# Another order of the phases of a step: where the attention probabilities are turned, and where their copies stand

## The chip, the cores and the metric

The kernel runs on one core of a Trainium2 chip. The metric is the device time of one execution in microseconds, taken as the median of several runs. Profiles are of one execution.

## The reference

A decoder of six layers works on `x` (4 batches of 256 rows by 128 columns) with a context of 4 x 256 rows by 64 columns. Three small attention blocks with one head follow it. Cut to what matters here:

```
for l in range(6):
    tn = ln(t, norm_g, norm_b)
    t = mha(tn, tn, sa_kv, sa_q, sa_ow, sa_ob, self_mask) + t
    tn = ln(t, norm_g, norm_b)
    t = mha(src, tn, ca_kv, ca_q, ca_ow, ca_ob, cross_mask) + t
    tn = ln(t, pre_g, pre_b)
    t = t + relu(tn @ ff_w1 + ff_b1) @ ff_w2 + ff_b2
# mha: 16 heads of 64; softmax(q k^T / 8, masked) v, then the output weights
```

## The kernel before, in words

**Steps.** The work of the decoder is cut into steps. A step belongs to one pair of heads of one batch element: 32 pairs of self-attention (`SELF`) and 32 of cross-attention make the 64 steps (`STEPS`) of a layer. Layer-steps 0 to 31 are self steps, 32 to 63 cross steps. The loop over layers (`Fori`) runs over steps 8 to 71, so that one body holds the end of one layer and the first 8 steps of the next. Ahead of it stands a short warm-up segment of steps 64 to 71, behind it a last segment, and behind that the stages of the three small blocks. All five engines run the same list of steps, each with its own order written out by hand in a function `steps`, and they meet in semaphores only.

**What a pair passes through.** For a pair s:

- queries (TensorE, L514): the pair's queries, and keys in self steps, go to `q_ps`, one bank for all pairs. ScalarE copies them to `q_hi` (take_q, L789), VectorE then writes the rest `q_lo` (take_q, L913). The queries of pair s+4 are made in step s, and wait until `q_lo` of pair s+3 is written.
- scores (TensorE, L493): 12 matmuls into two of three banks. They wait for `q_lo`, and for the exps of earlier pairs that free the banks.
- shift (VectorE, L889): scores plus mask and the row minimum, one call for each head j of the pair, two instructions each.
- exps (ScalarE, L768): two exps for each head, with the row sum.
- invert (VectorE, L902): reciprocal of the row sum of one head. It waits for that head's exps.
- scale_probs (GpSimd, L1146): the probabilities times the reciprocal.
- pair_turn (TensorE, L537): 8 transposes of a head's 64-row pieces, for both heads, into two banks of `turned`. It waits for GpSimd, and for both copies of the turned halves of the pair before.
- take_turned: ScalarE copies one bank to `probsT` (L779), VectorE the other (L908).
- pair_values (TensorE, L554): 8 matmuls of `probsT` with the values, into the bank `proj`. It waits for both copies, and for all fillers up to that step to be taken out of `proj`.
- take_att (ScalarE, L784): `proj` to `attT`.
- output (TensorE, L575): 4 matmuls of `attT` with the output weights, added up over 8 pairs in `out_ps`.

**Fillers.** Into 44 of the 64 steps a planner (`place`, L86) puts one further piece of TensorE work that uses the bank `proj` as well: a transposed normed row block (`norm_...`, L606), a part of the values (`v`, L615), the folded weights (`fold_q` L619, `fold_o` L624), the MLP (`mlp_up` L639, `mlp_down` L644). A filler waits until the attention result of two steps before is out of `proj` (`att_taken`), and the filler before it too. ScalarE or VectorE takes its result. In the last segment the empty steps 34 to 50 hold `context` fillers (L629, L631). The steps without a filler in a body are 24, 25, 26, 28, 29, 32, 33, 34, 36 to 42, 47, 48, 50, 66 and 71.

**Order in a step s.**

- TensorE (L727): scores of s+1, filler, queries of s+4, output of s-2, turn of s, values of s-1.
- ScalarE (L846): attT of s-2, filler, exps of s+1 (both heads), q_hi of s+4, turned half of s.
- VectorE (L1060): shift of s+1 head 0, filler (v, fold_q, mlp_down), shift head 1, normalise, invert head 0, residual add, turned half of s, invert head 1, moments, q_lo of s+4, aggregate and epsilon, splits of weights (`split_v` in steps 27 to 30, `split_qk` in 34, 37, ..., 55, `split_up` in 22 and 23).
- GpSimd (L1205): bias add, split of the normed rows, scale_probs of s+1, root.
- SyncE only loads the next layer's weights, at three places of a layer.

Residual adds with their statistics (L1002, L972, L978, L983) stand in steps 9, 17, 25, ..., 65 and in the four mlp_down steps.

Of the kernel before, what the change touches and what calls it, by code (L numbers as in the profile page):

```python
# [42 lines left out]
STEPS = 2 * SELF  # L43
LEAD = 4
# [230 lines left out]
def decoder_kernel(nc, t, out):  # L275
    ctx = ExitStack()
    with ctx:
# [214 lines left out]
        def _(pe):  # L492
# [233 lines left out]

            def steps(seg, final=False):  # L727
                for s in seg.steps:
                    if not (final and s >= STEPS - 1):
                        pair_scores(seg, s + 1)  # L730
                    if s in seg.plan:
                        filler(seg, seg.plan[s], weights_of(seg, s, seg.plan[s]), atts=values_before(seg, s, final))
                    if not (final and s >= STEPS - LEAD):
                        queries(seg, s + LEAD)
                    if not (final and s > STEPS + 1) and not (seg.plan is WARM and s < STEPS + 2):
                        output(seg, s - 2)
                    if not (final and s >= STEPS):
                        pair_turn(seg, s, 0)
                        pair_turn(seg, s, 1)
                    if not (final and s > STEPS) and not (seg.plan is WARM and s == STEPS):  # L740
                        pair_values(seg, s - 1)
                    for e in behind(s) if final else []:
                        stage(*e)
# [23 lines left out]
        def _(act):  # L767
# [16 lines left out]
            def take_att(seg, s):  # L784

                act.wait_ge(att_ready, seg.pair(s) + 1)
                nc.scalar.activation(attT[:, s % 2, :], att[:, 0:S], ACT.Copy).then_inc(att_taken, 1)  # L787
# [58 lines left out]
            def steps(seg, final=False):  # L846
                for s in seg.steps:
                    if s > seg.steps[0] and not (final and s > STEPS + 1) and not (seg.plan is WARM and s == STEPS + 1):
                        take_att(seg, s - 2)
                    heads = not (final and s >= STEPS - 1)  # L850
                    f = seg.plan.get(s, ("",))
                    if f[0] and f[0] not in RESIDUAL + ("v",):
                        take(seg.filler(f), f, seg.layer, turns=seg.turn(f) if f[0].startswith("norm") else 0)
                    if heads:
                        exps(seg, s + 1, 0)
                        exps(seg, s + 1, 1)
                    if not (final and s >= STEPS - LEAD):
                        take_q(seg, s + LEAD)
                    if not (final and s >= STEPS):
                        take_turned(seg, s)  # L860
                    for e in behind(s) if final else []:
                        stage(*e)
                if not final:
                    take_att(seg, seg.steps[-1] - 1)
# [4 lines left out]
            seg = warm_segment()  # L869
# [18 lines left out]
        def _(dve):  # L888
# [171 lines left out]
            def steps(seg, final=False):  # L1060
                for s in seg.steps:
                    heads = not (final and s >= STEPS - 1)
                    turns = not (final and s >= STEPS)
                    if heads:
                        shift(seg, s + 1, 0)
                    filled, f = seg.plan.get(s, ("",)), seg.residual_at.get(s)
# [12 lines left out]
                        invert(seg, s + 1, 0)  # L1079
                    if f and f[0] != "mlp_down":  # L1080
                        summed = add(seg, f)
                    if turns:
                        take_turned(seg, s)
                    if heads:
                        invert(seg, s + 1, 1)
                    normed = f in seg.normed
                    if normed:
                        dve.wait_ge(*summed)
                        moments(f[1])
                    if not (final and s >= STEPS - LEAD):  # L1090
                        take_q(seg, s + LEAD)
                    if normed:
                        aggregate(f[1], seg.norm_of(f))
                        add_eps(f[1], seg.norm_of(f))
# [176 lines left out]
```

## Time and profile before

| | us |
|---|---|
| median of 3 runs | 1927.15 |
| lowest, highest | 1922.92, 1928.17 |
| the profiled execution's own time | 1923.94 |
| span of its trace | 1922.1 |
| matmuls busy (TensorE) | 1710.1 |
| VectorE busy | 1455.7 |
| ScalarE busy | 1313.6 |
| GpSimd busy | 925.3 |

The span runs from the first to the last instruction, so 1.8 us of the execution lie around it. Busy is the sum of an engine's time in instructions, and TensorE's mean granted clock over the span was 0.983 of full speed. In the rows further down PE is TensorE's matmuls, PEld its weight loads, DVE VectorE, ACT ScalarE and POOL GpSimd; x is a number of instructions, and what stands in brackets is how long the engine was idle before a row and what ended it. "issue" is idle time for which no wait is seen.

### The profile page before, as it was taken

How to read it: one execution, taken by the hardware profiler on the slowest of the kernel's cores; microseconds unless marked ns; L12 is line 12 of the kernel's file. 1: busy time of each engine (PE TensorE's matmuls, PEld its weight loads, DVE VectorE, ACT ScalarE, POOL GpSimd, SP SyncE). 2: the span in 40 equal slices, each digit the busy share in tenths (PEclk: the TensorE clock that was granted, in tenths of full speed). 3: DMA queues.
4: the chain of work that ended last, by engine and by line, in shares of the span. 5: the costliest groups of instructions: out<-in, count | busy, mean ns of one | idle time of the engine just before them, and what ended most of it. 6: DMA issues, size and time to landing. Idle time of an engine off the chain costs nothing.

```text
span 1922.1 us, 59091 instructions
## 1 busy us (share of the span) xinstructions
PE 1710.1 (89%) x18680; PEld 1334.1 (69%) x18680; DVE 1455.7 (76%) x5605; ACT 1313.6 (68%) x4530; POOL 925.3 (48%) x1933
## 2 busy tenths in 40 slices
PE   4898899899988999998989988989898999999986
PEld 3676677677667777666777667767676777777764
DVE  5778877778887778877777887768887778876754
ACT  2676776667777666777767777667677767777752
POOL 2444555444555444555544455544455545444522
PEclk7999999999999999999999999999999999999997
DMA  6100100000010010010010010010010000000000
GB/s 170 35 2 2 48 2 2 23 29 2 14 35 2 2 50 2 2 47 2 2 50 3 2 47 2 2 50 2 2 47 2 2 15 2 2 2 2 2 2 11
DMA packets 52979, 34.69 MB, mean 18 GB/s; under 512 B 21552, under 2 KB 50096, under 8 KB 51888
## 3 DMA queue, kind: packets, MB, share of 16 engines
q1 hardware_dynamic: 52656, 30.64, 5.9%
q8 instruction: 171, 2.80, 0.6%
q14 instruction: 152, 1.25, 0.2%
HBM read 30.11 MB, written 0.52 MB: 16 GB/s over the span
## 4 chain that ended last, share of the span: by engine, by line
PE 41%; ACT 24%; DVE 17%; issue 16%; POOL 1%; DVEq 0%; DMA 0%; ACTq 0%; SPq 0%; POOLq 0%
ACT probs L774 15%; PE proj L571 8%; PE scores L509 7%; DVE scores L896 7%; PE turned L549 5%; PE q_ps L534 5%; PE out_ps L590 4%; ACT q_hi L793 3%; ACT probsT L782 3%; PE proj L615 3%; PE proj L644 3%; PE proj L639 2%; DVE min_u L896 2%; ACT attT L787 2%; PE proj L606 1%
## 5 line engine op out<-in xcount | busy, mean ns | idle before, releaser
L1151 POOL TENSOR_SCALAR probs<-probs,row_inv 128x256 f32<-128x256 f32 x1536 | 712.0, 480 | 800.6 <-DVE row_inv L906 798.9
L774 ACT ACTIVATE probs<-scores,min_u 128x256 f32<-128x256 f32 x1536 | 708.3, 474 | 367.2 <-DVE min_u L896 367.0
L896 DVE CUSTOM_DVE_ANT_0 scores<-scores,neg_self 128x256 f32<-128x256 f32 x768 | 306.7, 451 | 35.8 <-PE scores L509 26.8
L896 DVE CUSTOM_DVE_ANT_0 scores<-scores,neg_cross 128x256 f32<-128x256 f32 x768 | 303.9, 454 | 24.0 <-PE scores L509 19.4
L774 ACT ACTIVATION_READ_ACCUMULATOR probs<-scores,min_u 128x1 f32 x1536 | 314.5, 205 | 0.0
L911 DVE COPY probsT<-turned 128x512 f32<-128x512 f32 x384 | 260.5, 678 | 32.6 <-PE turned L549 28.3
L549 PE MATMUL turned<-ident,probs 64*128 64x64 f32 x6144 | 274.7, 229 | 0.0
L917 DVE TENSOR_TENSOR q_lo<-q_ps,q_hi 128x256 fp32r<-128x256 f32 (+1 forms) x384 | 213.4, 556 | 75.1 <-ACT q_hi L793 58.0
L906 DVE RECIPROCAL row_inv<-row_sum 128x2 f32<-128x2 f32 x768 | 125.7, 164 | 184.3 <-ACT probs L774 174.4
L549 PEld LDWEIGHTS turned<-ident,probs 64*128 64x128 f32 x6144 | 222.1, 139 | 46.6 <-issue 0.7
L782 ACT ACTIVATE probsT<-turned 128x512 f32<-128x512 f32 x384 | 237.2, 618 | 1.6 <-PE turned L549 1.6
L896 DVE DVE_READ_ACCUMULATOR2_ANT min_u<- 128x1 f32 x1536 | 216.8, 141 | 0.0
L571 PE MATMUL proj<-probsT,v 128*64 128x256 f32 x1536 | 208.2, 392 | 1.0 <-DVE v L961 1.0
L571 PE MATMUL proj<-probsT,src 128*64 128x256 f32 x1536 | 208.2, 392 | 0.0
L793 ACT ACTIVATE q_hi<-q_ps 128x256 fp32r<-128x256 f32 (+1 forms) x384 | 192.2, 500 | 8.1 <-PE q_ps L534 8.1
L787 ACT ACTIVATE attT<-proj 128x256 f32<-128x256 f32 x384 | 158.3, 412 | 3.1 <-PE proj L571 3.1
L509 PE MATMUL scores<-q_hi 64*128 64x256 f32 x768 | 129.9, 334 | 18.6 <-issue 15.7
L509 PEld LDWEIGHTS scores<-q_hi 64*128 64x128 f32 x768 | 73.1, 187 | 93.0 <-ACT probs L774 47.8
L534 PE MATMUL q_ps<-tn_hi,qk_hi 128*128 128x256 f32 x384 | 119.4, 311 | 18.5 <-DVE q_lo L917 13.7
L509 PE MATMUL scores<-src_hi,q_hi 64*128 64x256 f32 x768 | 127.9, 329 | 2.0 <-ACT probs L774 1.9
L509 PEld LDWEIGHTS scores<-src_hi,q_hi 64*128 64x128 f32 x768 | 71.8, 183 | 77.2 <-issue 52.7
L571 PEld LDWEIGHTS proj<-probsT,v 128*64 128x64 f32 x1536 | 93.5, 136 | 41.6 <-issue 1.1
(182 smaller groups left out, 3308.7 us busy)
## 6 DMA issues: line engine op xcount, KB each, us to landing
w_qkv<-in_sa_kv SPq DMA_DIRECT2D x6, 1024.0 KB, 5.8
w_qkv<-in_sa_q SPq DMA_DIRECT2D x6, 512.0 KB, 3.8
w_o<-in_sa_ow SPq DMA_DIRECT2D x6, 512.0 KB, 4.2
cw<-in_ca_qT SPq DMA_DIRECT2D x6, 512.0 KB, 6.3
cw<-in_ca_ow SPq DMA_DIRECT2D x6, 512.0 KB, 7.2
cw<-in_ca_kvT SPq DMA_DIRECT2D x24, 128.0 KB, 4.4
w_up<-in_ff_w SPq DMA_DIRECT2D x6, 256.0 KB, 2.8
w_down<-in_ff_w SPq DMA_DIRECT2D x6, 256.0 KB, 3.1
```

The costliest lines, as they stand in the source:

```text
L509: mm = nc.tensor.matmul(scores[:, score_bank(s, j), r, :], q[half, s % 4, 0, rows_at], keys, start=(i == 0), stop=(i == 2))
L534: mm = nc.tensor.matmul(q_ps[:, j, :], w, tn[:, b, :], start=(i == 0), stop=(i == 2))
L549: mm = nc.tensor.transpose(turned_half(h)[:, j, k, r, :], probs[half, 2 * (s % 2) + j, r, k * P:(k + 1) * P], ident[half, half])
L571: mm = nc.tensor.matmul(att[j * D:(j + 1) * D, 0:S], val, probsT[:, 2 * (s % 2) + j, k, :], start=(k == 0), stop=(k == RT - 1))
L774: e = nc.scalar.activation(probs[:, slot, r, :], scores[:, score_bank(s, j), r, :], ACT.Exp, bias=min_u[:, slot, r:r + 1], scale=-1.0, acc ...
L782: nc.scalar.activation(probsT_half(s, 1), whole_half(1), ACT.Copy).then_inc(turned_taken[1], 1)
L787: nc.scalar.activation(attT[:, s % 2, :], att[:, 0:S], ACT.Copy).then_inc(att_taken, 1)
L793: nc.scalar.activation(q_hi[:, s % 4, 0:n, :], q_ps[:, 0:n, :], ACT.Copy).then_inc(q_hi_taken, 1)
L896: d = nc.vector.tensor_tensor_reduce(out=scores[:, score_bank(s, j), r, :], in0=scores[:, score_bank(s, j), r, :], in1=neg_cross[:, b, :] ...
L911: nc.vector.tensor_copy(probsT_half(s, 0), whole_half(0)).then_inc(turned_taken[0], 1)
L917: nc.vector.tensor_tensor(q_lo[:, s % 4, 0:n, :], q_ps[:, 0:n, :], q_hi[:, s % 4, 0:n, :].bitcast(F32), ALU.subtract).then_inc(q_taken, 1)
L1151: g = nc.gpsimd.tensor_scalar(probs[:, slot, r, :], probs[:, slot, r, :], row_inv[:, slot, r:r + 1], 1.0, ALU.mult, ALU.mult)
```

## The change

TensorE's step becomes: turn of s-1 (both heads), scores of s+1, filler, queries, output, values of s-1. The turn of a pair thus runs at the head of the next step, right behind the values of the pair before. ScalarE's step becomes: attT of s-2, turned half of s-1, filler, exps head 0, q_hi, exps head 1. VectorE's step becomes: turned half of s-1, shift head 0, filler, shift head 1, normalise, invert head 0, add, q_lo, moments, invert head 1, aggregate and the rest. No instruction's shape changes, and GpSimd's and SyncE's programs stay.

```diff
--- before.py
+++ after.py
@@ -726,6 +726,10 @@
 
             def steps(seg, final=False):
                 for s in seg.steps:
+                    valued = not (final and s > STEPS) and not (seg.plan is WARM and s == STEPS)
+                    if valued:
+                        pair_turn(seg, s - 1, 0)
+                        pair_turn(seg, s - 1, 1)
                     if not (final and s >= STEPS - 1):
                         pair_scores(seg, s + 1)
                     if s in seg.plan:
@@ -734,10 +738,7 @@
                         queries(seg, s + LEAD)
                     if not (final and s > STEPS + 1) and not (seg.plan is WARM and s < STEPS + 2):
                         output(seg, s - 2)
-                    if not (final and s >= STEPS):
-                        pair_turn(seg, s, 0)
-                        pair_turn(seg, s, 1)
-                    if not (final and s > STEPS) and not (seg.plan is WARM and s == STEPS):
+                    if valued:
                         pair_values(seg, s - 1)
                     for e in behind(s) if final else []:
                         stage(*e)
@@ -847,17 +848,18 @@
                 for s in seg.steps:
                     if s > seg.steps[0] and not (final and s > STEPS + 1) and not (seg.plan is WARM and s == STEPS + 1):
                         take_att(seg, s - 2)
+                    if not (final and s > STEPS) and not (seg.plan is WARM and s == STEPS):
+                        take_turned(seg, s - 1)
                     heads = not (final and s >= STEPS - 1)
                     f = seg.plan.get(s, ("",))
                     if f[0] and f[0] not in RESIDUAL + ("v",):
                         take(seg.filler(f), f, seg.layer, turns=seg.turn(f) if f[0].startswith("norm") else 0)
                     if heads:
                         exps(seg, s + 1, 0)
-                        exps(seg, s + 1, 1)
                     if not (final and s >= STEPS - LEAD):
                         take_q(seg, s + LEAD)
-                    if not (final and s >= STEPS):
-                        take_turned(seg, s)
+                    if heads:
+                        exps(seg, s + 1, 1)
                     for e in behind(s) if final else []:
                         stage(*e)
                 if not final:
@@ -1060,7 +1062,8 @@
             def steps(seg, final=False):
                 for s in seg.steps:
                     heads = not (final and s >= STEPS - 1)
-                    turns = not (final and s >= STEPS)
+                    if not (final and s > STEPS) and not (seg.plan is WARM and s == STEPS):
+                        take_turned(seg, s - 1)
                     if heads:
                         shift(seg, s + 1, 0)
                     filled, f = seg.plan.get(s, ("",)), seg.residual_at.get(s)
@@ -1079,16 +1082,14 @@
                         invert(seg, s + 1, 0)
                     if f and f[0] != "mlp_down":
                         summed = add(seg, f)
-                    if turns:
-                        take_turned(seg, s)
-                    if heads:
-                        invert(seg, s + 1, 1)
+                    if not (final and s >= STEPS - LEAD):
+                        take_q(seg, s + LEAD)
                     normed = f in seg.normed
                     if normed:
                         dve.wait_ge(*summed)
                         moments(f[1])
-                    if not (final and s >= STEPS - LEAD):
-                        take_q(seg, s + LEAD)
+                    if heads:
+                        invert(seg, s + 1, 1)
                     if normed:
                         aggregate(f[1], seg.norm_of(f))
                         add_eps(f[1], seg.norm_of(f))
```

## Rows read from the trace of the kernel before

**Rows 1.** The page: engines over the span, then ScalarE's copy to q_hi.
```profile
PE 1710.1 (89%) x18680; PEld 1334.1 (69%) x18680; DVE 1455.7 (76%) x5605; ACT 1313.6 (68%) x4530; POOL 925.3 (48%) x1933
...
L793 ACT ACTIVATE q_hi<-q_ps 128x256 fp32r<-128x256 f32 (+1 forms) x384 | 192.2, 500 | 8.1 <-PE q_ps L534 8.1
```

**Rows 2.** Groups of matmuls, 78 to 1840 us: busy us, mean ns | idle before, releasers.
```profile
L571 PE MATMUL proj<-probsT,src 128*64 128x256 f32 x1520 | 206.1, 392 | 0.0
...
L509 PE MATMUL scores<-q_hi 64*128 64x256 f32 x732 | 122.9, 332 | 16.9 <-issue 15.7 <-ACT probs L774 1.2
...
L534 PE MATMUL q_ps<-tn_hi,c_hi 128*128 128x256 f32 x192 | 68.8, 358 | 24.9 <-DVE q_lo L917 24.2
...
L606 PE MATMUL proj<-ident,z 128*128 128x128 f32 x138 | 30.6, 304 | 38.7 <-ACT attT L787 35.8 <-issue 2.9
```

**Rows 3.** Windows: us, then busy (x) of PE, PEld, DVE, ACT, POOL; PEclk, DMA share, GB/s.
```profile
78.00:1840.00 1762.00, 1606.46 (x17976) 1253.13 (x17975) 1369.43 (x5291) 1249.49 (x4334) 881.42 (x1849) 1.00 0.05 15
681.75:760.32 78.57, 74.19 (x792) 58.42 (x792) 61.42 (x220) 53.89 (x180) 36.18 (x76) 0.98 0.07 23
760.32:840.83 80.51, 72.45 (x852) 54.98 (x851) 67.52 (x268) 58.84 (x213) 41.49 (x88) 1.00 0.12 29
840.83:860.75 19.92, 17.80 (x204) 14.22 (x202) 13.62 (x53) 14.53 (x54) 10.26 (x22) 1.00 0.01 1
860.75:877.10 16.35, 14.75 (x177) 11.00 (x176) 14.52 (x65) 11.37 (x42) 9.83 (x21) 1.00 0.01 3
877.10:982.96 105.86, 94.51 (x1049) 74.83 (x1050) 78.92 (x307) 73.87 (x254) 53.20 (x111) 1.00 0.04 9
```

**Rows 4.** The chain of waits, one cross step without filler: start, us, what.
```profile
825.99 0.62 PE q_ps L534 x3
826.61 0.45 PE out_ps L590 x4
827.05 0.65 PE turned L549 x16
827.70 1.01 PE proj L571 x8
828.71 0.94 PE scores L509 x12
```

**Rows 5.** Timeline of VectorE and ScalarE, same step and the one before.
```profile
821.47 0.37 DVE L929 CAST qk_hi<-w_qkv 128x256 fp32r<-128x256 f32 x1
...
822.38 0.42 DVE L896 CUSTOM_DVE_ANT_0 scores<-scores,neg_cross 128x256 f32<-128x256 f32 x1
...
823.27 0.47 ACT L774 ACTIVATE probs<-scores,min_u 128x256 f32<-128x256 f32 x1 [1.42 <-DVE min_u L896]
...
824.18 0.47 ACT L774 ACTIVATE probs<-scores,min_u 128x256 f32<-128x256 f32 x1
...
824.40 0.67 DVE L911 COPY probsT<-turned 128x512 f32<-128x512 f32 x1
...
824.99 0.21 ACT L774 ACTIVATION_READ_ACCUMULATOR probs<-scores,min_u 128x1 f32 x1
...
825.08 0.39 ACT L793 ACTIVATE q_hi<-q_ps 128x256 fp32r<-128x256 f32 x1
...
825.34 0.62 ACT L782 ACTIVATE probsT<-turned 128x512 f32<-128x512 f32 x1
...
825.85 0.42 DVE L896 CUSTOM_DVE_ANT_0 scores<-scores,neg_cross 128x256 f32<-128x256 f32 x1
```

**Rows 6.** Timeline: a filler's start behind attT, and two takers of fillers.
```profile
601.75 0.40 ACT L787 ACTIVATE attT<-proj 128x256 f32<-128x256 f32 x1
...
602.26 0.19 PEld L615 LDWEIGHTS proj<-v_hi,tn_hi 128*128 128x128 f32 x1 [0.56 <-issue]
...
708.23 0.69 DVE L961 COPY v<-proj 128x512 f32<-128x512 f32 x1 [0.17 <-PE proj L615]
...
852.50 0.84 ACT L809 ACTIVATE upT<-proj,b_up 128x256 f32<-128x256 f32 x2 [1.09 <-PE proj L639]
```

## The prediction

> **What bounds the kernel now.** I read the page first: TensorE's matmuls are busy for 89% of the span, VectorE for 76%, ScalarE for 68% [rows 1]. That says which engine is nearest to a bound, not what a step waits for, so next I looked at what stands idle ahead of each group of matmuls [rows 2]. Ahead of the values product (L571) there is nothing. The idle time sits behind the scores: ahead of the fillers (L606 waits for attT, 35.8 us) and ahead of the queries (L534 waits for q_lo, 24.2 us). The scores themselves lost 15.7 us to "issue", at the five ends of the loop over layers, about 3.1 at each; the change doesn't touch that.
>
> Third, the windows [rows 3]: from 78 to 1840 us TensorE idles 1762.00 - 1606.46 = 155.5 us, some 140 without the loop ends. This is the most that any new order can give. One layer (681.75 to 982.96, 301.2 us) is cut at the starts of scores: steps 8 to 23 (idle 4.4), 24 to 42 (8.1), 43 to 46 (2.1), 47 to 50 (1.6), 51 to 8 of the next layer (11.3, less the 3.1 of the loop end: 8.2). The stretches from 24 to 42 and 47 to 50 hold nearly all steps that have no filler and eight of the 14 steps with a split of weights on VectorE.
>
> **Two limits of a step.** The chain of waits gives TensorE's pieces [rows 4]: turn 0.65, values 1.01, output 0.44, scores 0.94; queries of a cross step took 0.62 with a restart behind a wait in it, an estimated 0.45 without, twice that less the restart in a self step. A cross step without filler is thus about 3.5 us if nothing waits, a self one 3.9; a filler adds 0.2 (norm), 0.8 (v, mlp_up) or 1.8 (mlp_down).
>
> The other limit is a loop through VectorE and ScalarE [rows 5]. Before: shift j=0 starts at 822.38, its exps at 823.27 (0.89), exps of both heads to q_hi at 825.08 (1.81), q_hi and then q_lo to the next shift at 825.85 (0.77): 3.47 us for a cross step. In a self step q_hi and q_lo take about 0.2 longer each (the page's mean of q_hi over both shapes is 0.50, the cross one 0.39, so the self one is 0.61 [rows 1, 5]): 3.9. A split of weights stands in this loop with 822.38 - 821.47 = 0.91.
>
> I test that on 24 to 42, where the windows show 80.5 us. Eight steps with self or part-self queries: 4 at 3.9 and 4 at 3.5, that is 29.6; eleven cross steps at 3.5: 38.5; eight splits (one of w_up left over from step 23, four of w_v, three of w_qk) at 0.91: 7.3; and three residual adds with their statistics, five or six small instructions, an estimate of 1.1 each: 3.3. Sum 78.7 against 80.5. So this stretch is bound by the loop, not by TensorE (72.5 busy).
>
> **The change, part by part.**
>
> (a) TensorE's order. Turn(s-1) moves from ahead of values(s-2) to behind it. No matmul is added or taken away, and each wait is still issued once; SP's and GpSimd's queues are the same. attT and q_lo get 0.65 us more before the filler or queries of the next step ask for them. What idles there today mostly goes. The other side: values(s-1) no longer has a turn between filler and itself. It waits for the copies of both turned halves and for the filler's own result, and today it waits for neither.
>
> (b) ScalarE takes attT right behind exps j=1, not behind q_hi and the turned half (0.62 [rows 5]): attT comes about 0.5 sooner. With (a) that covers nearly all waits of fillers.
>
> (c) VectorE copies its turned half (0.67 [rows 5]) at the head of a step. It stands behind the reciprocal of head j=1, and so behind exps j=1. ScalarE's q_hi now stands between the two exps. The loop becomes: shift to exps 0.89, exps j=0 0.91, q_hi 0.26 (823.27 to 824.18, 825.08 to 825.34), exps j=1 with its sum 1.02 (824.18 to 825.20), reciprocal and hand-over 0.1, copy 0.64: 3.8 us cross [rows 5], 4.0 self. So the loop gets 0.33 longer in cross steps, 0.1 in self steps. In steps with a filler TensorE still needs more than 3.8 to 4.0.
>
> **The sum for a layer.** TensorE-bound stretches: 4.4 + 2.1 + 8.2 = 14.7 us of idle time can go. New waits of values, by VectorE's and ScalarE's times in [rows 6]: mlp_up, whose two relus take 0.84 while only queries and output (0.9) run, with the hand-overs 0.3 late in 6 cross steps, 1.9; fold_q (c_hi on ScalarE and then c_lo on VectorE, estimated at 1.3 from copies of 0.6 to 0.7) 0.35 twice, 0.7; v in cross steps (0.69, behind shift j=0) 0.15 four times, 0.6; steps right after a split or an aggregate (18, 23, 56, 58), where v has no slack and the copy is 0.1 to 0.5 late, 1.3. Steps after these, where attT is late again, 0.9. Each real stop of TensorE also costs the hand-over: attT ended at 602.15, the next weight load began at 602.26, the matmul at 602.29 [rows 6], 0.14, some 14 times: 2.0. Together 7.4, which leaves a gain of 7.3.
>
> A rule to weigh here: the Trainium skill (TensorE: Matmul & The Clock Gate, Part 1, on the queue depths) says that TensorE's queue can pull weight loads ahead of matmuls in flight, while ScalarE and VectorE are strict first in, first out. Were the loads pulled past the wait too, the 2.0 us would be 0 and a layer would gain 9.3 instead of 7.3; the load 0.11 behind the end of attT speaks for 2.0, and I keep 2.0.
>
> Loop-bound stretches: 11 cross steps x 0.33 = 3.6 and 8 x 0.1 to 0.33 = 1.8 longer in 24 to 42, 5.4. Against that, today's waits of queries for q_lo and the statistics that stand in the loop (moments now fall under exps j=1, 3 x 0.35 = 1.1) and the chain's crossings to TensorE (80.5 - 78.7 = 1.8) go, and 0.9 is banked on entering: +1.6 us slower. In 47 to 50: 4 x 0.33 = 1.3 less the slack that mlp_down leaves ahead of it, taken as 1.3: 0.
>
> So a layer gains 7.3 - 1.6 = 5.7 us; six of them 34.2 (the last has no splits of attention weights and context fillers in the place of empty steps, which helps both orders). The warm-up's eight steps give some 1 us, the part behind 1840 us nothing. Sum 35 from the profiled execution's 1923.9: 1889 us. That execution is 0.2% under the median of 1927.15, which is no more than the runs differ among themselves.
>
> Unknown: whether turn behind values and values behind output stream as well as today's neighbours. The rows show 0.65 and 1.01 for the two after output and after turn [rows 4], nothing of the new neighbours. The nearest row for a phase that starts less smoothly is the 0.17 that a restart put on the queries (0.62 against 0.45). Bounds: a bit over half of that, 0.1 per step either way, 384 steps, 38 us more or less; I take 0, since the same phases are only exchanged.
>
> **Rivals.**
>
> 1. TensorE runs dense: nothing waits and all 140 us go, 1785 us. For it: TensorE's idle time is in one place and (a) and (b) both remove its cause. Against it: the 3.8 us loop against 3.5 in 16 steps of each layer. Chance 0.05. Between it and my forecast lies the case that the loop is shorter than I add up (the copy overlaps the next shift): 1850, chance 0.12.
>
> 2. Slower: values waits for VectorE's copy. Place: the head of each step, where the copy stands behind reciprocal j=1. It decides when the copy starts later than about 1.7 us into a cross step without filler (0.65 + 0.94 + 0.45 + 0.44 = 2.5 until values, less 0.67 and the hand-over of 0.14). In steady state the copy starts at 1.1 plus what the loop lags, and the loop lags 0.3 more each empty step and 0.9 at each split. Price: all 20 empty steps of a layer lose 0.33 (6.6), the 14 splits pass 0.3 each to TensorE (4.2), and the filler steps keep half of their 14.7: 3.5 us slower per layer, 21 in all, 1945. For it: today's copy starts at 824.40 and its values at 827.70 [rows 4, 5], 3.3 us; from the copy's head start at 0.65 to values at 2.5 it would be under 2. Against it: the slack of filler steps, 44 of 64. Chance 0.28.
>
> 3. No difference: gain and loss cancel (5.7 per layer is the difference of 7.3 and 1.6, each uncertain by half), 1921 to 1932. Chance 0.10. That the compiler undoes the order can't be: the queues are written by hand.
>
> **How the numbers follow.** Forecast 1889 us, chance 0.45 for the case itself (1865 to 1920). Range 1840 to 1952: it takes in the shorter loop and the slower rival, and leaves out the dense case and the far end of rival 2, with the bounds of the unknown. Some 0.3% (6 us) is what a measurement of this kernel can tell from no change. Faster 0.62 (0.45 + 0.12 + 0.05), same 0.10, slower 0.28.
>
> **What the changed profile would show.** Right: fillers (L606, L615, L644) with nearly no idle time ahead; idle time of 5 to 8 us a layer ahead of L571, by copies and proj takes; the chain through steps 32 to 42 runs shift, exps, reciprocal, copy, at 3.8 us a step, with that stretch as long as before or longer; steps 9 to 23 and 51 to 70 shorter. Wrong: L571 idle beyond 15 us a layer (rival 2), or none at all and steps 36, 37, 40 at 3.5 (rival 1); a turn or a values phase whose own length moved would show the unknown.

## The result, and the profile after

The changed kernel takes 1831.36 us (median of 4 runs, 1830.67 to 1832.01), the kernel before 1925.97 beside it: a ratio of 0.951, 95% interval 0.9493 to 0.9526. Faster was forecast, but 1889 and not below 1840: the gain is 94.6 us where 35 were summed.

The page of the changed kernel, engines and ScalarE's copy to q_hi, against [rows 1] (on the page an engine's busy us, share of the span and x instructions; for a group busy us, mean ns | idle us before it, by what it ended):

```profile
PE 1682.9 (92%) x18680; PEld 1320.1 (72%) x18680; DVE 1429.7 (78%) x5605; ACT 1324.2 (72%) x4530; POOL 947.6 (52%) x1933
...
L794 ACT ACTIVATE q_hi<-q_ps 128x256 fp32r<-128x256 f32 (+1 forms) x384 | 188.3, 490 | 17.1 <-PE q_ps L534 17.1
```

As many matmuls as before, yet busy for 27.2 us less. The span fell by 91.9 (1922.1 to 1830.2), so 64.7 of it is idle time of TensorE. The sum had 35 of idle time and nothing of busy time.

Groups of matmuls of the changed kernel, 78 to 1740 us (busy us, mean ns | idle before, releasers), against [rows 2]:

```profile
L571 PE MATMUL proj<-probsT,src 128*64 128x256 f32 x1508 | 204.5, 392 | 30.7 <-DVE probsT L913 17.3 <-DVE v L963 8.6 <-ACT upT L810 2.0
L571 PE MATMUL proj<-probsT,v 128*64 128x256 f32 x1480 | 201.4, 393 | 11.9 <-DVE probsT L913 6.8 <-DVE c_lo L926 3.4 <-DVE v L963 1.2
...
L534 PE MATMUL q_ps<-tn_hi,c_hi 128*128 128x256 f32 x192 | 68.8, 358 | 0.0
...
L606 PE MATMUL proj<-ident,z 128*128 128x128 f32 x138 | 30.3, 302 | 22.9 <-ACT attT L788 21.7 <-issue 1.1
```

The idle time has changed places as forecast. Ahead of the queries it is gone, ahead of the norm fillers 22.9 of 38.7 are left, and ahead of values, where there was none, now stand 42.6: 7 us a layer, within the forecast 5 to 8. Their places are only in part the forecast ones: in the layer below, 4.2 of its 7.1 us lie in the stretches bound by the loop, from 24 to 42 and from 47 to 50, for which the sum had no wait of values.

Windows of the changed kernel, cut at the same scores as [rows 3] (us, then busy of PE, PEld, DVE, ACT, POOL; PEclk, DMA share, GB/s):

```profile
650.86:724.08 73.22, 72.48 (x798) 57.94 (x794) 60.82 (x221) 54.41 (x180) 36.58 (x76) 0.97 0.08 25
724.08:804.10 80.02, 74.06 (x857) 55.22 (x853) 65.25 (x267) 58.75 (x211) 43.70 (x88) 1.00 0.12 29
804.10:822.53 18.43, 17.40 (x202) 13.95 (x204) 13.38 (x56) 15.30 (x55) 10.50 (x22) 1.00 0.01 2
822.53:839.75 17.22, 14.86 (x182) 10.98 (x177) 15.08 (x63) 11.39 (x42) 10.54 (x21) 1.00 0.01 3
839.75:938.16 98.41, 91.48 (x1048) 73.43 (x1050) 77.19 (x306) 74.49 (x253) 53.78 (x111) 1.00 0.04 9
78.00:1740.00 1662.00, 1570.63 (x17884) 1231.83 (x17884) 1339.17 (x5273) 1253.92 (x4315) 899.55 (x1840) 1.00 0.06 16
```

This layer takes 287.3 us, before 301.2. The three TensorE-bound stretches (rows 1, 3, 5) went from 204.35 to 190.06, 14.3 less; 24 to 42 from 80.51 to 80.02; 47 to 50 from 16.35 to 17.22, 0.9 longer. In the TensorE-bound stretches idle time fell by 9.2 and busy time by 5.1 (186.50 to 181.36).

Timeline of ScalarE and VectorE of the changed kernel in a cross step, against [rows 5]:

```profile
801.53 0.68 DVE L913 COPY probsT<-turned 128x512 f32<-128x512 f32 x1
802.13 0.42 DVE L898 CUSTOM_DVE_ANT_0 scores<-scores,neg_cross 128x256 f32<-128x256 f32 x1
802.26 0.63 PEld L571 LDWEIGHTS proj<-probsT,src 128*64 128x64 f32 x8 [0.65 <-DVE probsT L913]
802.26 1.08 PE L571 MATMUL proj<-probsT,src 128*64 128x256 f32 x8 [0.46 <-DVE probsT L913]
...
803.02 0.47 ACT L775 ACTIVATE probs<-scores,min_u 128x256 f32<-128x256 f32 x1 [1.57 <-DVE min_u L898]
...
803.93 0.38 ACT L794 ACTIVATE q_hi<-q_ps 128x256 fp32r<-128x256 f32 x1
...
805.00 0.23 ACT L775 ACTIVATION_READ_ACCUMULATOR probs<-scores,min_u 128x1 f32 x1
...
805.26 0.17 DVE L908 RECIPROCAL row_inv<-row_sum 128x2 f32<-128x2 f32 x1 [0.49 <-ACT probs L775]
805.35 0.67 DVE L913 COPY probsT<-turned 128x512 f32<-128x512 f32 x1
...
805.93 0.42 DVE L898 CUSTOM_DVE_ANT_0 scores<-scores,neg_cross 128x256 f32<-128x256 f32 x1
```

From shift to shift 805.93 - 802.13 = 3.80 us, the forecast figure (each step from 31 to 42 without a residual add or a split of weights takes 3.80 or 3.81), through the forecast links: exps with q_hi between them, the reciprocal that waits for the last row sum, the copy behind it. The two rows of L571 show a values product released by that copy: the copy ends at 801.53 + 0.68 = 802.21, load and matmul start at 802.26, 0.05 us later.

Timeline of TensorE in the changed kernel, the new neighbours:

```profile
668.51 1.08 PE L571 MATMUL proj<-probsT,v 128*64 128x256 f32 x8
...
669.52 0.71 PE L549 MATMUL turned<-ident,probs 64*128 64x64 f32 x16
...
670.05 0.36 PE L509 MATMUL scores<-q_hi 64*128 64x256 f32 x2
...
670.95 0.49 PE L615 MATMUL proj<-v_hi,tn_hi 128*128 128x512 f32 x1
```

Values still take 1.01. The turn takes 0.53 until scores start, where it took 0.65 until values started [rows 4]; over all turns that no wait interrupts the medians are 0.52 (328 turns) and 0.64 (382). So a phase's own length moved: the unknown that I had set at 0.

### The profile page after: what moved, and what is told of

It is laid out like the page before. It is cut to its first block, busy times and chain, and to the rows that moved or that the text cites. A ratio compares the mean times of both kernels' runs of the same rounds, so it can differ in the third digit from the quotient of the medians.

```text
span 1830.2 us, 59102 instructions
## 1 busy us (share of the span) xinstructions
PE 1682.9 (92%) x18680; PEld 1320.1 (72%) x18680; DVE 1429.7 (78%) x5605; ACT 1324.2 (72%) x4530; POOL 947.6 (52%) x1933
## 4 chain that ended last, share of the span: by engine, by line
PE 51%; DVE 18%; ACT 16%; issue 12%; POOL 1%; DVEq 1%; DMA 0%; ACTq 0%; SPq 0%; POOLq 0%
ACT probs L775 13%; PE proj L571 12%; PE scores L509 9%; PE turned L549 7%; DVE scores L898 7%; PE q_ps L534 6%; PE out_ps L590 4%; PE proj L615 3%; PE proj L644 3%; PE proj L639 2%; DVE probsT L913 2%; ACT q_hi L794 2%; DVE min_u L898 2%; DVE q_lo L919 1%; PE proj L606 1%
## 5 line engine op out<-in xcount | busy, mean ns | idle before, releaser
L1152 POOL TENSOR_SCALAR probs<-probs,row_inv 128x256 f32<-128x256 f32 x1536 | 736.7, 493 | 754.6 <-DVE row_inv L908 750.2
L775 ACT ACTIVATE probs<-scores,min_u 128x256 f32<-128x256 f32 x1536 | 718.1, 479 | 318.4 <-DVE min_u L898 310.1
L775 ACT ACTIVATION_READ_ACCUMULATOR probs<-scores,min_u 128x1 f32 x1536 | 320.2, 208 | 0.0
L571 PE MATMUL proj<-probsT,src 128*64 128x256 f32 x1536 | 208.1, 392 | 31.0 <-DVE probsT L913 17.3
L571 PE MATMUL proj<-probsT,v 128*64 128x256 f32 x1536 | 209.4, 394 | 13.7 <-DVE probsT L913 6.8
L794 ACT ACTIVATE q_hi<-q_ps 128x256 fp32r<-128x256 f32 (+1 forms) x384 | 188.3, 490 | 17.1 <-PE q_ps L534 17.1
L571 PEld LDWEIGHTS proj<-probsT,src 128*64 128x64 f32 x1536 | 94.3, 136 | 86.3 <-DVE probsT L913 23.5
L571 PEld LDWEIGHTS proj<-probsT,v 128*64 128x64 f32 x1536 | 94.5, 137 | 67.9 <-issue 8.6
L590 PE MATMUL out_ps<-fold_o,attT 128*128 128x128 f32 x768 | 121.8, 281 | 0.8 <-ACT attT L788 0.8
```

The lines of the kernel that those rows point to most:

```text
L571: mm = nc.tensor.matmul(att[j * D:(j + 1) * D, 0:S], val, probsT[:, 2 * (s % 2) + j, k, :], start=(k == 0), stop=(k == RT - 1))
L590: mm = nc.tensor.matmul(out_ps[:, r * P:(r + 1) * P], attT[:, s % 2, r * P:(r + 1) * P], w[:, c, :], start=(c == 0 and r == 0), stop=(c == ...
L775: e = nc.scalar.activation(probs[:, slot, r, :], scores[:, score_bank(s, j), r, :], ACT.Exp, bias=min_u[:, slot, r:r + 1], scale=-1.0, acc ...
L794: nc.scalar.activation(q_hi[:, s % 4, 0:n, :], q_ps[:, 0:n, :], ACT.Copy).then_inc(q_hi_taken, 1)
L1152: g = nc.gpsimd.tensor_scalar(probs[:, slot, r, :], probs[:, slot, r, :], row_inv[:, slot, r:r + 1], 1.0, ALU.mult, ALU.mult)
```

## The experiments

All ran against the kernel before (1924 to 1928 us beside them). The diffs are excerpts with the lines that move; conditions around them and small helpers are left out. Two theories at first: N, that the neighbours of TensorE's phases give a good part of the gain whatever the others do, and S, that all of it is slack, waits that went.

**1. TensorE's order alone.** Its hunk of the change; ScalarE and VectorE as before.

```diff
+                    if valued:
+                        pair_turn(seg, s - 1, 0)
+                        pair_turn(seg, s - 1, 1)
                     if not (final and s >= STEPS - 1):
                         pair_scores(seg, s + 1)
...
-                    if not (final and s >= STEPS):
-                        pair_turn(seg, s, 0)
-                        pair_turn(seg, s, 1)
```

> TensorE in the new order, ScalarE and VectorE in the old one. Theory N (neighbours): the turn lasts 0.52 us from its start to that of the scores where it lasted 0.64 to that of the values, because a phase of 64-row tiles now follows another one; about 45 of the 94 us come from this, whatever the others' order. It expects the turn at 0.52 here too and a time of 1850 to 1890. Theory S (slack): the 94 us are waits of TensorE that went, and need all three orders together. It expects the attT waits ahead of fillers to stay (ScalarE takes attT behind a turned half that now comes later) and 1905 us or more.

Measured 1985.3 us, ratio 1.0312 (1.0295 to 1.0329): 60 us slower. Groups of matmuls of this kernel, 78 to 1750 us:

```profile
L534 PE MATMUL q_ps<-tn_hi,c_hi 128*128 128x256 f32 x163 | 58.1, 356 | 46.3 <-DVE q_lo L918 46.3
...
L606 PE MATMUL proj<-ident,z 128*128 128x128 f32 x130 | 29.1, 307 | 46.6 <-ACT attT L788 43.8 <-issue 2.8
```

The counts are lower than in [rows 2] because this window leaves out the last 235 us of a span of 1984.7; even so more idle time stands ahead of both groups than there (24.9 and 38.7). The turn does last 0.52 until scores here too, and over the span TensorE's matmuls are busy for 1674.2 us, 35.9 less than before. So the neighbours' part of N is there, whatever the others' order: the kernels that keep TensorE's order and change ScalarE's, or ScalarE's and VectorE's (experiments 2, 5, 9 and 10), are busy for 1708 to 1712, as before (1710); VectorE's alone (experiment 6) for 1725. But the layer of [rows 3] takes 311.75 us for 301.21: waits took more. ScalarE still takes the turned half of s at the end of its step s, and TensorE now turns it at the head of s+1; attT and q_lo queue behind that copy. N's bound on the time falls; S's (1905 or more) holds, though it expected no loss.

**2. ScalarE's and VectorE's orders alone**, TensorE as before (the two other hunks).

```diff
+                        take_turned(seg, s - 1)
                     heads = not (final and s >= STEPS - 1)
...
-                    if not (final and s >= STEPS):
-                        take_turned(seg, s)
```

> ScalarE and VectorE in the new order, TensorE in the old one. N: the turn is back at 0.64 us, nothing of the 45 us; attT comes sooner, the loop of VectorE and ScalarE is 3.8 us in empty cross steps: 1885 to 1925. S: the two orders bring about half of the gain, 1870 to 1890.

Measured 1847.38, ratio 0.9596 (0.9578 to 0.9613). It is faster than either theory allowed (1870 to 1925): the two orders bring 77 us, not half of the gain. So TensorE's new order is worth 16 us on top of the other two, not the better part of the gain.

**3 and 4. A spare matmul ahead of the turn, or between turn and scores.** The changed kernel with one more 128x128 matmul a step; the waits of the scores stand ahead of both, so the two differ in the matmul's place alone. The first diff is of the matmul ahead, the second of the matmul behind.

```diff
+                    if not (final and s >= STEPS - 1):
+                        score_waits(seg, s + 1)
+                        spare(s + 1)
                     if valued:
                         pair_turn(seg, s - 1, 0)
                         pair_turn(seg, s - 1, 1)
```

> The changed kernel with one more 128-row matmul of 128 columns in each step, into a scores bank that is overwritten right after, ahead of the turn; the scores' waits stand ahead of both. N and S: 20 to 40 us over the changed kernel for the matmul itself, 1850 to 1872. The turn still lasts 0.52.

```diff
+                    if not (final and s >= STEPS - 1):
+                        score_waits(seg, s + 1)
                     if valued:
                         pair_turn(seg, s - 1, 0)
                         pair_turn(seg, s - 1, 1)
+                    if not (final and s >= STEPS - 1):
+                        spare(s + 1)
```

> The same matmul, but between the turn and the scores, with the same waits ahead of both. N: the turn is back at 0.64 and the kernel is 25 to 45 us slower than spare_ahead. S: no more than 5 us from spare_ahead.

Measured 1949.32 ahead (ratio 1.0124, 1.0105 to 1.0144) and 2063.77 behind (1.0726, 1.0709 to 1.0744). Timeline of TensorE with the matmul ahead:

```profile
704.93 0.49 PE L521 MATMUL scores<-ident 128*128 128x128 f32 x2
705.35 0.72 PE L558 MATMUL turned<-ident,probs 64*128 64x64 f32 x16
705.87 0.37 PE L509 MATMUL scores<-q_hi 64*128 64x256 f32 x2
```

and with it behind:

```profile
707.81 0.71 PE L558 MATMUL turned<-ident,probs 64*128 64x64 f32 x16
708.45 0.49 PE L521 MATMUL scores<-ident 128*128 128x128 f32 x2
708.87 0.39 PE L509 MATMUL scores<-q_hi 64*128 64x256 f32 x2
```

The turn lasts 0.52 ahead of scores and 0.64 ahead of a matmul on 128 rows, and here no wait stands between the two. So the 0.12 is no wait's price: it comes with a phase on 128 rows (128*128 in the shape) behind one on 64 (64*128). Of the 114 us between the two kernels, lengths of phases are only (0.12 + 0.02) x 384 = 54: turn and spare matmul take 1.06 against 0.94, scores 0.91 against 0.89. By the pages, TensorE's busy time differs by 54.3 (1824.4 and 1878.7) and the rest is idle time. The group of matmuls behind the early wait, with the matmul ahead, over the span:

```profile
L521 PE MATMUL scores<-ident 128*128 128x128 f32 x766 | 187.7, 327 | 43.9 <-ACT probs L788 40.0
```

and with it behind:

```profile
L558 PE MATMUL turned<-ident,probs 64*128 64x64 f32 x6144 | 276.9, 228 | 114.1 <-ACT probs L788 65.8 <-issue 38.0 <-POOL probs L1165 3.3
```

More idle time stands behind the early wait with the matmul behind the turn; why it closes later there is not shown. Both kernels came out slower than either theory expected, first of all because the matmul was underrated. It takes 0.42 us until the next phase starts (704.93 to 705.35), 161 us in 384 steps, where 20 to 40 had been expected. Ahead of the turn it raises TensorE's busy time by 141.5 us over the changed kernel's while its idle time falls by 22; behind the turn idle time rises by 33. S is refuted on the lengths; as a price for the neighbours the pair is unclean.

**5. ScalarE's order alone.** The edit is ScalarE's hunk.

```diff
+                    if not (final and s > STEPS) and not (seg.plan is WARM and s == STEPS):
+                        take_turned(seg, s - 1)
...
                     if heads:
                         exps(seg, s + 1, 0)
-                        exps(seg, s + 1, 1)
                     if not (final and s >= STEPS - LEAD):
                         take_q(seg, s + LEAD)
-                    if not (final and s >= STEPS):
-                        take_turned(seg, s)
+                    if heads:
+                        exps(seg, s + 1, 1)
```

> Only ScalarE in the new order. The two copying engines in the new order and TensorE in the old one gave 1847. Theory Att: what TensorE waited for was attT, which stood behind q_hi and the turned half on ScalarE; ScalarE's order alone brings most of it, 1850 to 1875. Theory Q: it was q_lo and the loop through VectorE, so ScalarE alone brings little, 1895 to 1925, and VectorE alone most.

Measured 1841.45, ratio 0.9561 (0.9547 to 0.9576): 85 of the 94.6 us, somewhat more than even theory Att expected (1850 to 1875). The windows from step 8 to 23, from 24 to 42 and from 51 to 8, of this kernel:

```profile
653.49:727.73 74.24, 73.98 (x792) 58.46 (x792) 59.98 (x220) 54.90 (x181) 36.35 (x76) 0.98 0.07 24
727.73:807.40 79.67, 72.46 (x851) 55.04 (x849) 65.56 (x268) 58.88 (x212) 43.53 (x88) 1.00 0.12 29
...
841.98:941.52 99.54, 94.30 (x1049) 74.87 (x1050) 76.77 (x307) 74.30 (x253) 53.56 (x111) 1.00 0.04 9
```

In the TensorE-bound stretches (74.24, 18.22 and 99.54) it idles 6.0 us, the loop end of 3 included, against 17.8 before, and values wait for nothing. The changed kernel is 1.9 us shorter there: busy 4.7 less (186.04 to 181.36), new waits 2.7 more.

**6. VectorE's order alone.** The edit is VectorE's hunk.

```diff
+                        take_turned(seg, s - 1)
                     if heads:
                         shift(seg, s + 1, 0)
...
-                    if turns:
-                        take_turned(seg, s)
-                    if heads:
-                        invert(seg, s + 1, 1)
+                    if not (final and s >= STEPS - LEAD):
+                        take_q(seg, s + LEAD)
...
+                    if heads:
+                        invert(seg, s + 1, 1)
```

> Only VectorE in the new order. Att: ScalarE still takes attT last, so 1900 us or more; it may be slower than before, since q_lo waits for q_hi behind both exps and the reciprocal of head j=1 now waits behind q_lo. Q: 1850 to 1890.

Measured 2050.8, ratio 1.0646 (1.063 to 1.0662), 125 us slower. Groups of matmuls of this kernel, 78 to 1750 us:

```profile
L549 PE MATMUL turned<-ident,probs 64*128 64x64 f32 x5296 | 239.7, 230 | 46.2 <-DVE probsT L911 45.4 <-issue 0.5
...
L606 PE MATMUL proj<-ident,z 128*128 128x128 f32 x126 | 28.3, 307 | 61.7 <-ACT attT L787 59.2 <-issue 2.5
```

The turn of a step now waits for the copy that VectorE makes at the head of the step, and what stands behind the turn goes late with it. (This window too leaves out the end of the longer span, 302 us.)

**7. The reciprocal moved behind the copy.** The changed kernel with VectorE's invert of head 1 behind the turned half of the next step. This tests the loop (theory L): the copy no longer waits for the exps.

```diff
                         take_turned(seg, s - 1)
+                    if s > seg.steps[0] and seg.plan is not WARM and not (final and s >= STEPS):
+                        invert(seg, s, 1)
...
-                    if heads:
+                    if heads and seg.plan is WARM:
                         invert(seg, s + 1, 1)
...
+                if seg.plan is PLAN:
+                    invert(seg, seg.steps[-1] + 1, 1)
```

> The changed kernel with the reciprocal of head j=1 moved behind the copy of the turned half in the next step, so that the copy no longer waits for exps j=1. Theory L: in steps without filler the loop shift, exps, q_hi, exps, reciprocal, copy, shift of 3.8 us is the bound, and without the copy it is 3.2, under TensorE's 3.4 to 3.5. It expects steps 24 to 42 at 73 to 77 us instead of 80.0, steps 47 to 50 at 16 or less instead of 17.2, and 1790 to 1810 us. Rival P: the later reciprocal makes GpSimd's scaling late, TensorE waits at the turn for it, 1825 to 1850.

Measured 1791.6, ratio 0.9298 (0.9285 to 0.9311), as L expected. Timeline of VectorE, then the window from 24 to 42:

```profile
746.33 0.68 DVE L913 COPY probsT<-turned 128x512 f32<-128x512 f32 x1
...
746.93 0.16 DVE L908 RECIPROCAL row_inv<-row_sum 128x2 f32<-128x2 f32 x1
...
747.53 0.43 DVE L898 CUSTOM_DVE_ANT_0 scores<-scores,neg_cross 128x256 f32<-128x256 f32 x1 [0.44 <-PE scores L509]
```

```profile
709.18:784.62 75.44, 71.80 (x857) 54.73 (x851) 65.13 (x265) 58.22 (x210) 41.77 (x88) 1.00 0.13 31
```

The copy stands before the reciprocal, the shift behind them now waits for TensorE's scores, and the stretch is 4.6 us shorter (80.02 to 75.44); 47 to 50 lost 1.4 (17.22 to 15.78).

**8. Scores ahead of the turn.** The changed kernel with the two exchanged.

```diff
+                    if not (final and s >= STEPS - 1):
+                        pair_scores(seg, s + 1)
                     if valued:
                         pair_turn(seg, s - 1, 0)
                         pair_turn(seg, s - 1, 1)
-                    if not (final and s >= STEPS - 1):
-                        pair_scores(seg, s + 1)
```

> The changed kernel with the scores ahead of the turn. Theory N as it stands: the 0.12 us are lost wherever a 128-row phase follows a 64-row one, so the three phases last as long together as in the changed kernel (scores and turn to the filler's start 1.4 us). The copies come 0.9 us later and VectorE's shift waits behind its copy, so the loop costs more: 1850 to 1900 in all. If only turn next to the values ahead of it mattered, the three would last 0.1 longer.

Measured 1881.94, ratio 0.9766 (0.9751 to 0.9781), 51 us slower than the changed kernel. The two phases together last as long as there: scores take 0.82 until the turn starts (702.91 to 703.73; median of 382) and the turn 0.58 to 0.59 until a filler or queries start, 1.40 against 0.52 + 0.88. In the order before they take 0.64 + 0.90. Either order of turn and scores has only one change from 64 to 128 rows; the order before had two (turn to values, scores to filler). The 51 us are no lengths of phases, then: the layer takes 293.26 us for 287.30, 2.4 of it from 24 to 42. The page of this kernel has the place of the waits:

```profile
L509 PE MATMUL scores<-src_hi,q_hi 64*128 64x256 f32 x768 | 128.4, 330 | 59.0 <-ACT probs L775 58.8
...
L509 PE MATMUL scores<-q_hi 64*128 64x256 f32 x768 | 130.2, 334 | 37.1 <-ACT probs L775 30.0
```

Scores, now first in the step, wait 96.1 us, 88.8 of it for exps at the least; in the changed kernel, where the turn runs ahead of them, it is 6.0. That the copies, which come 0.8 us later, make the exps late through the loop is argued and not shown.

**9 and 10. ScalarE's two moves apart**, each on the kernel before: q_hi between the exps (theory Q), and the turned half behind attT of the next step, which puts attT ahead of it (theory Att).

```diff
                         exps(seg, s + 1, 0)
-                        exps(seg, s + 1, 1)
                     if not (final and s >= STEPS - LEAD):
                         take_q(seg, s + LEAD)
+                    if heads:
+                        exps(seg, s + 1, 1)
```

> The kernel before with one move: ScalarE's q_hi between the two exps; its turned half stays last. ScalarE's whole new order alone gave 1841. Theory Att (what counts is attT ahead of the turned half, 0.5 us): this half of the order brings little, 1895 to 1925. Theory Q (what counts is q_hi and with it q_lo 0.9 us sooner, so that the next shift starts sooner): 1850 to 1885.

```diff
                         take_att(seg, s - 2)
+                    if not (final and s > STEPS) and not (seg.plan is WARM and s == STEPS):
+                        take_turned(seg, s - 1)
...
-                    if not (final and s >= STEPS):
-                        take_turned(seg, s)
```

> The kernel before with the other move: ScalarE copies its turned half behind attT of the next step, q_hi stays behind both exps. Att: 1845 to 1875, nearly all of what ScalarE's order gave, and the attT waits ahead of fillers gone. Q: 1890 to 1925.

Measured 1903.75 (ratio 0.988, 0.9865 to 0.9895) and 1852.61 (0.9605, 0.9589 to 0.9621). The turned half gives some 75 of ScalarE's 85 us, q_hi 24 by itself and 11 on top. Groups of matmuls of the kernel with the turned half moved, 78 to 1740 us, have 17.1 us of idle time ahead of L606, 38.7 before; ahead of all fillers of the layers (L606 to L644) together it is 25.4, 99.4 before. That is the gain, and ahead of the queries nothing is won (38.0 us, 33.5 before). Att holds, though its waits are not gone altogether.

**11. The splits of weights moved too.** Kernel 7 with split_v and split_qk right behind the shift of head 1, where VectorE waits for the exps.

```diff
                         shift(seg, s + 1, 1)
+                    if seg.plan is PLAN and s - SPLIT_V in range(4):
+                        split_v(s - SPLIT_V, seg.layer + 1)
+                    if seg.plan is PLAN and s in SPLIT_QK:
+                        split_qk(SPLIT_QK[s], seg.layer + 1)
...
-                    if seg.plan is PLAN and s - SPLIT_V in range(4):
-                        split_v(s - SPLIT_V, seg.layer + 1)
-                    if seg.plan is PLAN and s in SPLIT_QK:
-                        split_qk(SPLIT_QK[s], seg.layer + 1)
```

> The kernel with the late reciprocal (1791.6), and VectorE's splits of attention weights moved from the end of a step to behind the shift of head j=1, where VectorE waits for exps. If the splits (0.9 us, 12 a layer) are what still delays the copy there, steps 24 to 42 fall from 75.4 to 70 to 74 us and the time to 1770 to 1785. Rival: behind the shift they delay the reciprocal of head j=0 and q_lo, so queries wait and nothing is gained, 1786 to 1800.

Measured 1776.8, ratio 0.9217 (0.9205 to 0.923): the fastest of all, 54.6 us under the changed kernel. Timeline of VectorE, then the window from 24 to 42:

```profile
747.33 0.29 DVE L931 CAST qk_hi<-w_qkv 128x256 fp32r<-128x256 f32 x1
...
747.65 0.43 DVE L933 TENSOR_TENSOR qk_lo<-w_qkv,qk_hi 128x256 fp32r<-128x256 f32 x1
...
748.50 0.16 DVE L908 RECIPROCAL row_inv<-row_sum 128x2 f32<-128x2 f32 x1
```

```profile
704.09:776.87 72.78, 69.94 (x857) 54.13 (x852) 63.73 (x265) 58.08 (x210) 41.28 (x88) 1.00 0.13 32
```

The split ends ahead of the reciprocal, and the stretch is down to 72.8 us with TensorE idle for 2.8. It was loop-bound to the end, by the copy and by the splits.

**12. TensorE's and ScalarE's orders, VectorE's as before.**

```diff
+                        take_turned(seg, s - 1)
                     heads = not (final and s >= STEPS - 1)
...
-                    if not (final and s >= STEPS):
-                        pair_turn(seg, s, 0)
-                        pair_turn(seg, s, 1)
```

> TensorE and ScalarE in the new order, VectorE in the old one, in which the copy of the turned half stands behind the reciprocal of head j=0 and now waits for a turn that runs only at the head of TensorE's next step; q_lo and the next shift stand behind it. Theory: the three orders go together, so 1900 us or more, though TensorE's and ScalarE's new orders are both in. Rival: VectorE's place of the copy doesn't matter, 1825 to 1845.

Measured 1905.2, ratio 0.988 (0.9865 to 0.9895). Groups of matmuls, 78 to 1740 us:

```profile
L534 PE MATMUL q_ps<-tn_hi,qk_hi 128*128 128x256 f32 x361 | 117.0, 324 | 37.3 <-DVE q_lo L919 37.1
...
L534 PE MATMUL q_ps<-tn_hi,c_hi 128*128 128x256 f32 x176 | 64.4, 366 | 51.2 <-DVE q_lo L919 50.7
```

VectorE stops at a turned half that TensorE delivers in the next step, and q_lo, behind it, comes late. TensorE's and VectorE's moves belong together: on top of ScalarE's order, TensorE's alone loses 64 us, VectorE's alone 6, both gain 10. TensorE's and VectorE's moves without ScalarE's were not tried.

## Why the prediction was wrong

Direction, most places of the waits and the loop were right; three terms of the sum were mis-sized, all to the same side. In the layer of [rows 3] the gain is 13.9 us where 5.7 were summed, 8.2 more; times six that is 49 of the 57 us missed. Nearly all of the other 8 comes from the other layers: that one gained least, and cut at the same scores the others gained 14.3 to 16.8, the last segment 15.4 and the warm-up 1.8. Of the 8.2, 5.1 are the first term below, 2.0 the second and 1.2 the third.

- **The step that failed: the neighbours, taken as 0.** "The same phases are only exchanged" was wrong. TensorE's busy time in the 41 TensorE-bound steps fell by 5.1, 0.12 a step, a bit over the bound of 0.1 drawn from a restart; experiments 3 and 4 show it directly (0.64 and 0.52). Over the span it is the 27.2 us on the page, within the bound of 38, less than 384 x 0.12 = 46: from 24 to 42 TensorE's busy time rose by 1.6 a layer. Experiment 1 has the shorter phase and is 60 us slower all the same, so it is time won only where nothing else waits.
- **New waits of values, summed at 7.4 with their hand-overs and the late attT.** Measured: what idles in the TensorE-bound stretches of the changed kernel is 8.7, less 3.3 of the loop end, 5.4. Only 2.9 of it stands ahead of values, hand-overs included, in ten stops: v 1.9 in four (summed at 0.6), mlp_up's relus 0.5 in four (1.9), fold_q 0.5 in two (0.7), the copy none (1.3). Ahead of the norm fillers, for attT, are 1.9 (0.9), and 0.5 lies elsewhere. The hand-overs were too dear as well, 14 stops at 0.14. That price holds for fillers behind attT in the kernel before (0.145 in median ahead of L615 and of L644, 0.24 ahead of L606), but not for values: in the 102 cases in which their weight load was released late by a copy or a take of a filler it starts 0.05 us behind it (median), and so ten stops cost 0.5 for 2.0. The Trainium skill (TensorE: Matmul & The Clock Gate, Part 1, on the queue depths), weighed in the prediction, would have made it 0. The trace agrees with neither sum: the weight load isn't pulled past the wait (it starts at 802.26, with the matmul), but a stop costs only 0.05 beyond the copy's end.
- **Loop-bound stretches, +1.6 forecast, +0.4 measured** (-0.5 from 24 to 42, +0.9 from 47 to 50). The loop of 3.8 us was right (3.80), and experiments 7 and 11 show that it bounds these stretches: taking the copy out gave 4.6 and 1.4 us, the splits 2.7 more. So the credits against the 5.4 us from 24 to 42 were larger than the 3.8 I gave. One that I had not counted stands in the traces: a split of weights makes the loop 0.68 us longer in the changed kernel (781.00 to 785.49, 4.49, against 3.81 for the next step) where it made it 0.93 longer before (4.40 from 817.98 to 822.38, against 3.47), some 2 us for eight splits. How the rest divides, no run separates. The slack of mlp_down that was to pay for 47 to 50 did not.
- **(b) was named and then booked wrongly.** I treated ScalarE's move as help for (a). By itself it gives 85 us; (a) and (c) together add 10. I subtracted the new waits from the common 14.7 without asking whether ScalarE's order alone would get them without any new wait. It gets 11.9 of them, and values wait for nothing. So with the neighbours at the right price the working would still have missed this: that most of the gain needs neither (a) nor (c).

**The rivals.** The second, values behind VectorE's copy, has its mechanism in the rows (24.1 of the 42.6 us ahead of L571), but the copy is late by tenths in nine loop-bound steps of the layer and stops TensorE in none of the TensorE-bound ones (from 8 to 23 L571 idles 0.7, by fillers). The slack of the filler steps spoke against it, as written. The in-between case (1850) came nearest in time, but by another mechanism: it asked for a shorter loop, and the loop was 3.8. The dense case has not come: 91.4 us are idle from 78 to 1740. Experiment 11 is nearest to it with 1776.8, and there the loop had been opened.

**What the profile was to show.** L571 at 5 to 8 us a layer (7), the loop at 3.8, the first and the last stretch shorter, 24 to 42 "as long as before or longer" (0.5 shorter, a miss) and fillers with nearly no idle time (a miss: the norm fillers keep 22.9 us, and 22.2 in experiment 11). A moved length was named as the mark of the unknown, and it is what came.

## What to carry to other kernels

When a change moves work on several engines that run fixed orders, cost each engine's move alone first: here the cheapest one, a copy put behind the hand-off that others wait for, holds four fifths of the gain (some 75 of 94.6 us), and two others lose 60 and 125 us by themselves. Follow the loop between two engines from link to link and ask of each link whether it has to stand in it; taking a copy and the splits of weights out of it gave 55 us more. And don't set the price of new neighbours at nothing because the phases are the same: look for the rows in which such neighbours already stand.

## What the runs showed of the hardware

- A phase of small matmuls on 64 rows costs 0.12 us more when the next phase is on 128 rows (turn 0.64 against 0.52, medians of 382 and 328 turns), also with no wait between (experiments 3 and 4). The scores show the like: 0.90 ahead of a 128-row phase, 0.82 ahead of the turn. Why is not shown.
- A weight load of values that waits for a VectorE or ScalarE copy begins 0.05 us after the copy's end (102 cases) and isn't pulled past the wait. For fillers behind attT the figure is larger, 0.11 for the load and 0.14 for the matmul (medians of 79 cases of L615 in the kernel before): a hand-over read at one place doesn't hold for another. Why is not shown.
- One more 128x128 matmul (two records in the trace) between two other phases took 0.42 us until the next one started, also where nothing waited.
